# A transformer block of four stages on one core: merges and key tiles after the routing, an earlier place for the gathers, and another order in the first attention

### Which function is being tuned?

```python
# x: 4 x 512 tokens of 512;  2048 tokens = 16 tiles of 128
x = x + gamma * attention0(layernorm(x), ctx, ctx)       # 8 heads, float32, softmax over 512 columns
x = x + moe(layernorm(x))                                # 8 experts, top 2, LoRA on gate and experts
#   router_logits = x @ gate.T + x @ gate_delta.T;  top_k(softmax, 2)
#   gup = x @ (gate_up[e] + 2 * loraA.loraB);  h = silu(g) * u;  out = h @ (down[e] + 2 * loraA.loraB)
x = x + attention1(layernorm(x), ctx, ctx, Wq, Wkv, Wp)  # 16 heads, 2048 keys, q, k, v and weights rounded to int8 steps
h = silu(xn @ lut[gate_idx].T) * (xn @ lut[up_idx].T)    # weights decoded from 16 values by index
x = x + h @ lut[down_idx].T
```

### What was edited?

Five things. In the first attention ScalarE's exponential of step m + 1 no longer goes ahead of the copy of step m - 1 and the scaling of step m. The merges leave the routing loop: after the routing come four key tiles, each with a block of twelve merges behind it (KFRONT is 4, so twelve key tiles stay for the sparse loop). The wait for the LoRA factors moves behind the routing with them, the wait for the experts' weights too. The gathers move from the start of piece 12 to the end of piece 11. In the query stage the keys of the first two heads are loaded during the loop, ScalarE's and VectorE's split of Wp moves into the loop, and the gathers' buffer `yg` moves to lie over the tiles KS and QS; rvb gets a copy, `rvq`, that the value rounding reads.

```diff
-KFRONT = 6
+KFRONT = 4
...
             for t in range(KFRONT):
                 k_ctx(t + 2)
-                if 0 < t < KFRONT - 1:
+                if t:
                     k_save(t - 1)
...
-            k_save(KFRONT - 2)
             weight_in(vW, "Wkv", D, "wv_in")
...
             for t in range(NT):
                 sp.wait_ge(S["qt_out"], t + 1)
...
+                if t == 3 * NT // 4:
+                    sp.wait_ge(S["combined"], NT)
+                    for par in range(2):
+                        keys_in(par, par)
             for par in range(2):
                 sp.wait_ge(S[f"qt_saved{par}"], 16 * NT // 2)
+            queries_in(0, 0)
+            queries_in(1, 1)
             sp.wait_ge(S["wp_ready"], 2)
-            head_in(0, 0)
-            head_in(1, 1)
...
-            between = {5: (6, sort_tokens), 12: (1, results_in)}
+            between = {5: (6, sort_tokens), 11: (13, results_in)}
...
 # TensorE
-            pe.wait_ge(S["lora_in"], 32)
             for t in range(NT):
                 logits(t)
-                for n in range(3 * t, 3 * t + 3):
-                    merge0(n)
                 if t + 2 < NT:
                     token_turn(t + 2)
...
+            pe.wait_ge(S["lora_in"], 32)
...
-            pe.wait_ge(S["merged"], E * WPARTS)
-            for t in range(KFRONT):
-                k_project(t)
-                if t:
-                    k_turn(t - 1)
+            for n, (e, c) in enumerate(MERGES):
+                if n % (E * WPARTS // KFRONT) == 0:
+                    t = n // (E * WPARTS // KFRONT)
+                    k_project(t)
+                    if t:
+                        k_turn(t - 1)
+                rows = slice(2 * R * (e // 2), 2 * R * (e // 2) + 2 * R)
+                if n >= 4:
+                    pe.wait_ge(S["merged"], n - 3)
+                if n == 3:
+                    pe.wait_ge(S["slots_ready"], 1)
+                nc.tensor.matmul(bank((2, 3, 6, 0)[n % 4]), lA[rows, c * P:(c + 1) * P], lB[rows, e % 2, 0 if c < DC else 1],
+                                 start=True, stop=True).then_inc(S["merge_done"], 1)
...
 # ScalarE
-            exp0(0)
             for m in range(4 * NT):
-                if m + 1 < 4 * NT:
-                    exp0(m + 1)
+                exp0(m)
                 if m:
                     turned0(m - 1)
                 scaled0(m)
...
+                if t == NT // 2 + 2:
+                    act.wait_ge(S["wp_scaled"], DC)
+                    nc.scalar.copy(wH1[:], wr[:]).then_inc(S["wp_hi"], 1)
+                    nc.scalar.copy(bpr[0:1, 0], bp[0:1]).then_inc(S["wp_hi"], 1)
             q_out(NT - 1)
-            act.wait_ge(S["wp_scaled"], DC)
-            nc.scalar.copy(wH1[:], wr[:]).then_inc(S["wp_hi"], 1)
-            nc.scalar.copy(bpr[0:1, 0], bp[0:1]).then_inc(S["wp_hi"], 1)
...
 # VectorE: the routing loop keeps its sixteen normalisations and gF, and its merges go to
-            for t in range(KFRONT):
-                k_scale(t)
-                k_ints(t)
-                k_parts(t)
+            for n, (e, c) in enumerate(MERGES):
+                if n % (E * WPARTS // KFRONT) == 0:
+                    t = n // (E * WPARTS // KFRONT)
+                    k_scale(t)
+                    k_ints(t)
+                    k_parts(t)
+                dve.wait_ge(S["merge_done"], n + 1)
+                nc.vector.scalar_tensor_tensor(out=WM[:, e, c], in0=bank((2, 3, 6, 0)[n % 4]), scalar=2.0,
+                                               in1=WM[:, e, c], op0=ALU.mult, op1=ALU.add).then_inc(S["merged"], 1)
...
+            ch.link(nc.vector.tensor_copy(rvq[:], rvb[:]))
             for t in range(6):
                 combine(t)
...
+                if t == 3 * NT // 4:
+                    dve.wait_ge(S["wp_hi"], 2)
+                    nc.vector.tensor_tensor(bpr[0:1, 1], bp[0:1], bpr[0:1, 0].bitcast(F32), ALU.subtract).then_inc(S["wp_ready"], 1)
+                    nc.vector.tensor_tensor(wL1[:], wr[:], wH1[:].bitcast(F32), ALU.subtract).then_inc(S["wp_ready"], 1)
```

More of the change, by code:

```diff
@@ L170, in build @@
             with ExitStack() as s2:
+                yg = sb(s2, "yg", [P, YB, TOPK, D], F32)
                 bq = sb(s2, "bq", [P, D], F32)
@@ L179, in build @@
                 qts = sb(s2, "qts", [P, 2, D], BF16)
+                rvq = sb(s2, "rvq", [P, D], F32)
                 vii = sb(s2, "vii", [P, 2, D], I16)
@@ L183, in build @@
                 wL0 = sb(s2, "wL0", [P, DC, D], F32R)
-                yg = sb(s2, "yg", [P, YB, TOPK, D], F32)
                 bp = sb(s2, "bp", [P, D], F32)
@@ L442, in _, with keys_in, queries_in, values_in @@
             weight_in(wr[:], "Wp", 0, "wp_in")
+            def keys_in(h, par):
+                for k in range(3):
+                    sp.dma_start(KS[HD * k:HD * (k + 1), par:par + 1], kt_d[k:k + 1, bass.ds(h * HD, HD)].rearrange("a d n -> d a n")).then_inc(S[f"head_in{par}"], 16)
+            def queries_in(h, par):
+                for k in range(3):
+                    sp.dma_start(QS[HD * k:HD * (k + 1), par:par + 1], qt_d[bass.ds(h * HD, HD)].rearrange("(a d) n -> d a n", a=1)).then_inc(S[f"head_in{par}"], 16)
+            def values_in(h, par):
+                sp.dma_start(VK[:, par:par + 1].rearrange("p a t d -> p a (t d)"),
+                             VI[:, bass.ds(h, 1)].rearrange("p a t d -> p a (t d)")).then_inc(S[f"vh_in{par}"], 16)
             for t in range(NT):
@@ L446, in _ @@
                              qts[:, t % 2].rearrange("p (c n) -> p c n", c=DC)).then_inc(S[f"qt_saved{t % 2}"], 16)
+                if t == 3 * NT // 4:
+                    sp.wait_ge(S["combined"], NT)
+                    for par in range(2):
+                        keys_in(par, par)
             for par in range(2):
                 sp.wait_ge(S[f"qt_saved{par}"], 16 * NT // 2)
+            queries_in(0, 0)
+            queries_in(1, 1)
             sp.wait_ge(S["wp_ready"], 2)
[L451 to L454, removed]
-            def values_in(h, par):
-                sp.dma_start(VK[:, par:par + 1].rearrange("p a t d -> p a (t d)"),
-                             VI[:, bass.ds(h, 1)].rearrange("p a t d -> p a (t d)")).then_inc(S[f"vh_in{par}"], 16)
-            head_in(0, 0)
-            head_in(1, 1)
             sp.wait_ge(S["v_cast"], NT)
@@ L469, in _ @@
                     sp.sem_inc(S["sp_passed"], 1)
-                    head_in(2 * j + 2 + par, par)
+                    keys_in(2 * j + 2 + par, par)
+                    queries_in(2 * j + 2 + par, par)
                     sp.wait_ge(S["pv_done"], UNROLL * j + NT * (par + 1))
@@ L1325, in _ @@
             straight()
-            def xn0(t):
+            for t in range(NT):
                 nc.vector.tensor_scalar(XN[:, t], X[:, t], mu[:, t:t + 1], rstd[:, t:t + 1],
                                         ALU.subtract, ALU.mult).then_inc(S["xn_ready"], 1)
[L1330 to L1349, removed]
+                if t == 1:
+                    dve.wait_ge(S["router_in"], 48)
+                    dve.wait_ge(S["gmerge"], 1)
+                    nc.vector.scalar_tensor_tensor(out=gF[:], in0=bank(5)[:, 0:DC * E].rearrange("p (c e) -> p c e", c=DC),
+                                                   scalar=2.0, in1=gW[:], op0=ALU.mult, op1=ALU.add).then_inc(S["gW_ready"], 1)
             ended()
@@ L1458, in _ @@
             ended()
+            dve.wait_ge(S["w_in"], 32 * E)
             def heads(x):
@@ L1608, in v_ints @@
                     dve.wait_ge(S["v_cast"], t - 1)
-                nc.vector.tensor_tensor(vii[:, t % 2], VF[:, t], rvb[:], ALU.mult).then_inc(S["vi_ready"], 1)
+                nc.vector.tensor_tensor(vii[:, t % 2], VF[:, t], rvq[:], ALU.mult).then_inc(S["vi_ready"], 1)
             dve.wait_ge(S["x_back"], 64)
+            ch.link(nc.vector.tensor_copy(rvq[:], rvb[:]))
             for t in range(6):
@@ L1627, in _ @@
                     v_ints(2 * t - NT + 1)
+                if t == 3 * NT // 4:
+                    dve.wait_ge(S["wp_hi"], 2)
+                    nc.vector.tensor_tensor(bpr[0:1, 1], bp[0:1], bpr[0:1, 0].bitcast(F32), ALU.subtract).then_inc(S["wp_ready"], 1)
+                    nc.vector.tensor_tensor(wL1[:], wr[:], wH1[:].bitcast(F32), ALU.subtract).then_inc(S["wp_ready"], 1)
             ended()
-            dve.wait_ge(S["wp_hi"], 2)
-            nc.vector.tensor_tensor(bpr[0:1, 1], bp[0:1], bpr[0:1, 0].bitcast(F32), ALU.subtract).then_inc(S["wp_ready"], 1)
-            nc.vector.tensor_tensor(wL1[:], wr[:], wH1[:].bitcast(F32), ALU.subtract).then_inc(S["wp_ready"], 1)
             def negated_scales(h, par):
```

### What does the profiler show before the change?

How to read it: one execution, slowest core, us unless ns; L and a number is a source line. 1 busy time by engine, 2 the same in 40 slices (tenths; PEclk the granted TensorE clock), 3 DMA queues, 4 the chain that set the end, 5 groups by cost and what they waited for, 6 DMA issues and landing times.

```text
span 2180.2 us, 37598 instructions
## 1 busy us (share of the span) xinstructions
PE 1834.0 (84%) x13990; PEld 1179.2 (54%) x13990; DVE 1562.1 (72%) x2705; ACT 1106.6 (51%) x1692; POOL 1808.4 (83%) x1167
## 2 busy tenths in 40 slices
PE   3888888599999807768888888888888889999997
PEld 1333354244444405536665656565666667777775
DVE  5888855566653438979999999999999574333333
ACT  3666611111111101369999999999999321112120
POOL 7999970899999988999999999999999999994000
PEclk9999965899999957779999999999999999999998
DMA  3444511834444335121011010110110011000002
GB/s 116 143 149 168 184 57 44 263 114 133 123 137 168 102 92 187 30 54 28 29 43 31 29 28 29 42 32 28 29 57 12 11 39 39 8 34 32 13 0 77
DMA packets 102398, 159.75 MB, mean 73 GB/s; under 512 B 43632, under 2 KB 45696, under 8 KB 101456
## 3 DMA queue, kind: packets, MB, share of 16 engines
q1 hardware_dynamic: 91856, 123.55, 17.8%
q0 software_dynamic: 10368, 33.83, 4.8%
HBM read 96.92 MB, written 58.33 MB: 71 GB/s over the span
## 4 chain that ended last, share of the span: by engine, by line
DVE 39%; PE 27%; POOL 18%; ACT 8%; issue 5%; DMA 1%; SPq 1%; DVEq 0%; ACTq 0%
DVE sc L1648 28%; POOL pick L539 10%; PE PS L283 6%; PE PS L285 6%; PE PS L284 6%; POOL dec L557 6%; ACT pr L1017 4%; PE PS L617 3%; DVE pt L1661 2%; ACT pr L1023 2%; PE PS L736 1%; POOL xs_scratch L569 1%; ACT PT L1030 1%; PE PS L723 1%; POOL dec L539 1%
## 5 line engine op out<-in xcount | busy, mean ns | idle before, releaser
L539 POOL TENSOR_SCALAR pick<-ix,lut 128x512 f32<-128x512 int32 (+1 forms) x495 | 1008.4, 2038 | 39.0
L557 POOL TENSOR_TENSOR dec<-dec,pick 128x512 f32<-128x512 f32 (+1 forms) x495 | 629.2, 1271 | 34.3
L1648 DVE TENSOR_SCALAR_CACHE_REDUCE sc<-PS,nsq 128x1024 f32<-128x1024 f32 x512 | 634.7, 1277 | 7.4 <-PE PS L921 7.4
L1178 ACT ACTIVATE ei<-sc,nb 128x2048 int16<-128x2048 f32 x256 | 522.4, 2041 | 20.3 <-DVE nb L1653 18.7
L921 PE MATMUL PS<-KS,QS 96*128 96x512 bf16 x1024 | 312.5, 387 | 91.5 <-DVE sc L1648 65.0
L932 PEld LDWEIGHTS PS<-idb,ei 128*128 128x128 bf16 x4096 | 244.6, 98 | 101.5 <-ACT ei L1178 39.1
L932 PE MATMUL PS<-idb,ei 128*128 128x128 bf16 x4096 | 274.0, 219 | 16.4 <-ACT pt L1186 15.1
L1186 ACT COPY pt<-PS 128x512 int32<-128x512 int32 x448 | 249.5, 617 | 0.3 <-PE PS L932 0.3
L945 PEld LDWEIGHTS PS<-VK,pt 128*128 128x128 f16 x4096 | 140.1, 96 | 60.2 <-issue 0.6
L1066 ACT COPY xT<-PS 128x512 f32<-128x512 f32 x39 | 22.9, 586 | 282.9 <-PE PS L796 282.9
L1096 ACT ACTIVATE sg<-PS 128x512 f32<-128x512 f32 (+1 forms) x44 | 26.3, 598 | 272.6 <-PE PS L285 272.6
(11 more groups left out here) (219 smaller groups left out, 3068.4 us busy)
## 6 DMA issues: line engine op xcount, KB each, us to landing
xs_scratch<-WM SPq DMA_DIRECT2D x39, 256.0 KB, 3.8
XN<-xs_scratch SPq DMA_DIRECT2D x39, 256.0 KB, 3.0
WM<-in_gup SPq DMA_DIRECT2D x8, 1024.0 KB, 7.6
ix<-in_idx POOLq DMA_DIRECT2D x30, 256.0 KB, 3.2
w_scratch<-dec POOLq DMA_DIRECT2D x30, 256.0 KB, 2.4
WR<-w_scratch SPq DMA_DIRECT2D x5, 1536.0 KB, 6.5
kt_scratch<-X SPq DMA_DIRECT2D x48, 128.0 KB, 3.1
KS<-kt_scratch SPq DMA_DIRECT2D x48, 128.0 KB, 2.7
```

The costliest lines, as they stand in the source:

```text
L539: return nc.gpsimd.tensor_scalar(dst, here, float(j), lut[:, j:j + 1], ALU.is_equal, ALU.mult)
L557: nc.gpsimd.tensor_tensor(value, value, pick[:, j % 3, 0:n], ALU.add).then_inc(S["pool_own"], 1)
L1178: nc.scalar.activation(ei[:, k % 2], sc[:, k % 4], ACT.Exp, bias=nb[:, k % 4:k % 4 + 1], scale=-1.0, accum_out=es[:, par, q:q + 1]).then_i ...
L1648: nc.vector.tensor_scalar(sc[:, k % 4, half * 1024:(half + 1) * 1024], score_slot(half), nsq[:, par, q:q + 1], FMAX, ALU.mult, ALU.min, ac ...
```

### How fast was the old version?

| what | us |
|---|---|
| time, median of 3 (range) | 2180.75 (2178.68 to 2187.38) |
| profiled execution: its time / its span | 2182.28 / 2180.2 |
| first attention, 45 to 280: busy PE / DVE / ACT / POOL | 187.7 / 192.7 / 152.1 / 224.2 |
| routing with merges, 280 to 360: PE / DVE, granted clock | 74.0 / 43.1, 0.54 |
| sparse loop, 420 to 760: PE / DVE, granted clock | 330.4 / 183.7, 0.99 |
| queries, 830 to 955: DVE / PE | 107.7 / 83.2 |
| second attention, 955 to 1690: DVE / ACT / PE | 724.4 / 724.2 / 642.8 |
| last matmul of the routing loop ends; slots known; scatter starts | 362.5; 378.6; 378.95 |
| first transpose of the sparse loop; its last store issued | 424.46; 760.44 |
| one key tile to the next on VectorE, ahead of the sparse loop | 5.8 (395.94 to 401.75) |
| ten key tiles in the sparse loop, PE: projection + turn | 36.5 + 9.2 |
| piece 11's last but one pick; first gather | 781.22; 794.97 |
| Wp's split (ACT, DVE); last query load; first score | 941.9 to 947.8; 950.4 to 953.7; 953.85 |

### What did the forecast say?

Sparse loop and GpSimd were to be ready together at about 722 to 726 us, against 795 for the first gather: 69 us, plus about 4 in the query stage. 2180.75 - 73 = 2108 us, 8 in 10 between 2088 and 2126.

### Faster or slower?

The edit saved 2.7% of the run time.

| | us |
|---|---|
| after, median of 4 (range) | 2122.35 (2121.42 to 2123.6) |
| before, on the same chip, median of 4 | 2180.13 |
| ratio after / before, 95% interval | 0.9729 (0.9707 to 0.9751) |
| span of the profiled execution | 2119.8 (before 2180.2) |

The account below looks back on a forecast made before the run.

Parts of the forecast that it names:

- The first attention: First attention: without TensorE and ScalarE waiting on each other, a step takes 3.4 instead of 3.79 us; 64 steps give 25 us.
- The routing without merges: Routing loop: sixteen token tiles without three LoRA merges each, 2.0 us of TensorE per tile, end about 33 us sooner.
- GpSimd's wait: Ahead of the scatter: of GpSimd's 62.1 us waiting for the slots about 58 go, so its decode moves up.
- The blocks of merges and key tiles behind the routing: After the routing: merges with four key tiles take about 59 us, against 46 before, so 13 us are lost.
- Ten or twelve key tiles in the sparse loop: Sparse loop, bounded by TensorE: two more key tiles inside it cost 2 x 4.6 us.
- The gathers' place: Gathers stand 14 us earlier in GpSimd's order; loop and GpSimd both ready at about 722 to 726 us.
- The query stage: Before the second attention: keys loaded ahead and Wp split inside the query loop save about 4 us.
- The strongest way to the other side: First attention: exponential without look-ahead waits for maxima, steps take 5 us, total about 2195 us; slower given 0.02.

### Why was the prediction right, and where a term missed?

**The main cause of the 58 us** is that two ways to the same point became shorter together. The gathers of the experts' results wait for GpSimd, which decodes weights ahead of them, and for the sparse loop's last result on TensorE. Before the change GpSimd was the later by 32 us (first gather at 795.0; the last store was issued at 760.4 us and takes some 2 us to land). The first attention ended 33 us sooner for both. The merges' move and the gathers' earlier place then took another 24 us from the first gather, by letting GpSimd reach it sooner; TensorE's own way from the attention's end to that store was lengthened, by 8 us (478.6 to 486.8).

*The first attention.* The forecast was that TensorE and ScalarE had been waiting for each other in turn, and that without it a step would take 3.4 instead of 3.79 us, 25 us in all. The mechanism was right and the size too small: long runs of steps take 3.09 us, TensorE's own three products with no wait, the average step 3.28, and the stage ended 32.9 us sooner. Alone, in the kernel before, that order gave 2147.5 us, 33 to 36 less; taken back out of the whole change it cost 24.3.

*The routing without merges.* Forecast 33 us, measured 29.5. The token loop itself got shorter as reckoned (an old token tile took 4.57 us, a new one 2.45, sixteen of them 34 us). About 6 us were given back in the small VectorE operations behind it, 20.4 instead of 14.1 us: GpSimd, which used to stand and wait by then, was still decoding beside them. In every run in which GpSimd stood and waited there, they took 14.1 us again.

*GpSimd's wait.* GpSimd had stood 62.1 us for the slots, and about 58 of these were to go. All of it went: the slots came at 316.2 us, before GpSimd had decoded up to the scatter (318.9). The scatter began at 319.0 instead of 378.95 us, and GpSimd was ready for the gathers at 723.7 us, where 722 to 726 had been forecast.

*The blocks of merges and key tiles behind the routing: this is the step that missed.* The prediction summed VectorE's work, "48 x 0.65 + 4 x 5.8 us of VectorE and some waits is about 59 us", which leaves 4.6 us for the waits. From the slots to the sparse loop it was 74.0 us, and in 15.0 of them VectorE waited for three projections of key tiles. The sum left out that each of these stands on TensorE behind all twelve merges of the block before, so that VectorE has nothing to do meanwhile. A projection took 5.0 to 6.2 us here, with a granted clock of 0.64 over the blocks, where it had taken 3.67 before the change, in a stretch granted 1.00 (384 to 408 us). By these numbers the slower projections are about 6 of the 15 us, an estimate; no run changed the clock alone. With each projection moved behind the first four merges, into TensorE's own idle time, the blocks took 56.0 us, the last store was issued at 717.5 instead of 735.7, and the kernel took 2109.2 us (2102.0 to 2114.8), 13.2 less.

That the total missed by no more than 14 us is in part luck. By the forecast's own terms the sparse loop's last store is issued at 724.6 us, and it was at 735.7: the blocks took 15 us more and the routing 3.5, and the first attention gave 8 more than was reckoned. For the same reason 2109 us with the projections moved is not the forecast's 2108 come true: the loop was then 7 us earlier than forecast, and GpSimd set the gathers.

*Ten or twelve key tiles in the sparse loop.* Forecast 9.2 us more, measured 9.6.

*The gathers' place.* The prediction let the loop and GpSimd be ready together. GpSimd was ready when forecast, but the loop's last result came 12 us later and became what the gathers wait for; GpSimd stood idle for 14.3 us ahead of them. So the place gave nothing in the end: with the gathers put back to the start of piece 12 alone the kernel took 2124.6 us, no difference that can be told from the spread. With the merges back in the routing loop (six key tiles behind it) and the gathers moved the kernel took 2130.7 us, 8.4 more, with GpSimd late again: its first gather ran at 748.9 us, 17 us after the last result had landed. With only the attention changed, neither move made, the first gather ran at 765.1 us instead of 738.0. One of the two moves hides most of the other: either the scatter starts sooner or the gathers stand sooner, and beyond that TensorE decides.

*The query stage.* Forecast 4 us, measured 2.6 from the first gather to the first score. At the stage's end the loads and the split of Wp gave 5.3 us: TensorE stood idle 8.0 instead of 13.3 us ahead of the first score. It was 13.1 us with only the attention changed, and 7.3 to 8.3 in the other four runs, which had the new query stage. Ahead of that 2.7 us were lost again, 1.9 of them between the first gather and the first combine (4.9 to 6.8 us). That stretch was 6.5 to 6.9 us in the three runs in which the gathers waited for the loop's last result and 4.9 to 5.1 in the four others; the rest is left open.

*The strongest way to the other side*, a first attention whose exponential waits for the row maxima, at 5 us a step, did not happen: ScalarE's exponential shows no idle time. Its price was mis-summed as well: with 64 steps of 5 instead of 3.79 us the forecast's own terms give about 2208 us, not 2195.

### What carries over to other kernels?

Where two in-order engines must both reach a point, write down when each gets there before and after; a part of the change is worth only what it takes from the later one, so the worths of the parts don't add up (here 2 us for the gathers' place, 8 for the merges and key tiles and 24 for the attention's order when each is taken back alone, of 58 in all; the query stage was not taken back). When work moves into alternate blocks on two engines, follow the chain of dependences over both, not the busier engine's work alone: here TensorE could run only four merges ahead of VectorE, so the projection behind a block's last merges was on the path almost in full, 15 us for three. And an engine whose software pipeline issues a step too far ahead can lock itself to its neighbour, 3.79 instead of 3.28 us a step here: look for two engines whose idle times name each other.

### What did the runs show of the hardware?

Some of VectorE's small operations took far longer beside a decoding GpSimd. A product of 128 x 16 numbers with its neighbour, and a copy of 128 x 32, in the routing after the change with GpSimd's additions at that time (first fence), against the product and the copy with the exponential ahead again, GpSimd waiting (second fence). Columns: start us, length us, operation.

```profile
303.03 0.17 DVE L1406 TENSOR_TENSOR wk<-rm 128x16 f32<-128x16 f32 x1
303.23 1.82 DVE L1407 TENSOR_TENSOR wk<-rm 128x16 f32<-128x16 f32 x1
...
306.37 1.88 DVE L1416 COPY routes<-routes 128x32 f32<-128x32 f32 x1
...
303.75 1.25 POOL L564 TENSOR_TENSOR dec<-dec,pick 128x512 f32<-128x512 f32 x1
...
306.96 1.25 POOL L564 TENSOR_TENSOR dec<-dec,pick 128x512 f32<-128x512 f32 x1
```

```profile
332.71 0.18 DVE L1409 TENSOR_TENSOR wk<-rm 128x16 f32<-128x16 f32 x1
...
335.08 0.18 DVE L1418 COPY routes<-routes 128x32 f32<-128x32 f32 x1
```

0.18 us became 1.82 and 1.88. Both stretched operations began shortly ahead of one of GpSimd's additions and ended with it: at 305.05 and 308.25 us, where the additions ended at 305.00 and 308.21. The Trainium skill's page "SBUF — State Buffer", section "SBUF: two separate sides", says that VectorE and GpSimd share one pair of ports, and that whoever starts first holds it for its whole instruction, the other being blocked; on VectorE's side it counts operations in a two-port mode and, against a GpSimd operation that reads SBUF, those with two SBUF inputs. The ends of the two operations agree with that. The neighbour does not: it has two SBUF inputs too, and it ran in its usual 0.17 us at 303.03, within GpSimd's picks (299.76 to 303.78 us), so a hold for the whole of each GpSimd operation is not what this trace shows.

TensorE can be busy almost without a stop and still be granted the lower clock: in the routing loop after the change (255 to 296 us) its matmuls filled 39.79 of 41 us at a granted clock of 0.50, the lower of its two levels (1.2 GHz). The clock had been 1.00 to 251.6 us, and between the attention's end at 248.9 and 255.6 us TensorE worked for 1.05 us. Columns: stretch, its length, busy us of PE, PEld, DVE, ACT, POOL, granted clock, DMA share, GB/s.

```profile
255.00:296.00 41.00, 39.79 (x192) 39.30 (x192) 14.32 (x26) 10.66 (x17) 38.88 (x25) 0.50 0.23 82
...
316.00:391.00 75.00, 52.04 (x154) 27.00 (x154) 53.89 (x89) 4.50 (x6) 63.79 (x51) 0.64 0.49 165
```

The blocks of merges and key tiles that followed (316 to 391 us), with 5 to 6 us of idle TensorE in each, were granted 0.64.
